# A graph network's source buckets padded to 256 rows instead of 512, four blocks to a unit; the rank product reads its ranks from PSUM

### Which function is being tuned?

```python
def _L1_gnn_ref(h, edge_index, adj_v, deg_v, W, b, deg_coeff, coeff_param, scale_param):
    Wh = h @ W + b                                # 12500 x 64
    row, col = (edge_index[0], edge_index[1])     # row = src, col = dst (edges are sorted by dst)
    sc = jax.nn.softplus(deg_coeff[0] * deg_v + deg_coeff[1])
    Wr = Wh[row]
    Wc = Wh[col]
    dot = jnp.sum(Wr * Wc, axis=-1)
    nr = jnp.sqrt(jnp.sum(Wr * Wr, axis=-1))
    nc = jnp.sqrt(jnp.sum(Wc * Wc, axis=-1))
    sim = dot / jnp.maximum(nr * nc, EPS)
    sim_pos = jax.nn.relu(sim)
    sim_neg = -jax.nn.relu(-sim)
    base = adj_v * sc * (row != col)
    prop_pos = jax.ops.segment_sum((base * sim_pos)[:, None] * Wc, row, num_segments=n_nodes)
    prop_neg = jax.ops.segment_sum((base * sim_neg)[:, None] * Wc, row, num_segments=n_nodes)
    coeff = jax.nn.softmax(coeff_param)
    return jax.nn.softplus(scale_param) * (coeff[0] * prop_pos + coeff[1] * prop_neg + coeff[2] * Wh)
```

### What does the change do?

A block (now a "part") has 256 rows, two 128-row columns, and a unit has four of them. Each bucket is padded to a multiple of 256 rows. The number of units is worked out from the sizes: 248 before, 224 after, still of 1024 rows. The additions to H are four of 128x64 a unit, not two, each of them waited for; the register loads are 8 each two units on both engines. The bucket table has 7 columns of 128, not 4. In the rank stage the product reads the counts from PSUM, where it read ScalarE's copy; the wait for the product of the group before moves from ScalarE's copy to TensorE's first matmul into that bank.

```diff
-UNIT = 2 * COLS
+PARTS = 4
+PART = 2 * P
+UNIT = PARTS * PART
 NU = 8
-UNITS = -(-(EP // COLS + NT) // (2 * NU)) * NU
+UNITS = -(-(EP // PART + NT) // (PARTS * NU)) * NU
+IDS = UNITS * PARTS // P
...
-        bucket_units = bucket_d.rearrange("(u a p j) f -> u p a (j f)", a=2, p=P, j=TILES)
+        bucket_units = bucket_d.rearrange("(u q p j) f -> u p q (j f)", q=PARTS, p=P, j=2)
...
                             pe.wait_ge(s_reached[1], done(0, h, buf, 1))
+                        if buf or not at_start(h):
+                            pe.wait_ge(s_ranked[k], done(0, h, buf, 1))
                         pe.matmul(ps_rank[k][:, 0:CB], last_row, reached[:, 1 - k], start=True, stop=False)
...
-                if buf % NB == 0:
-                    pe.wait_ge(s_halves, 1)
+                if buf % 2 == 0:
+                    pe.wait_ge(s_parts, 1)
                     buckets[:] = nc.values_load_multi_w_load_instructions(
-                        bucket_at[0:1, 0, ds(h * (2 * NU) + 2 * buf, 2 * NB)], engines=(mybir.EngineType.PE,),
+                        bucket_at[0:1, 0, ds(h * (PARTS * NU) + PARTS * buf, 2 * PARTS)], engines=(mybir.EngineType.PE,),
...
-                for a in range(2):
-                    for j in range(TILES):
-                        mm = pe.matmul(summed[buf % 2][:, a], onehot[:, buf % NB, a * TILES + j],
-                                       w_msg[:, buf % 2, a * TILES + j], start=j == 0, stop=j == TILES - 1)
+                for k in range(SLOTS):
+                    mm = pe.matmul(summed[buf % 2][:, k // 2], onehot[:, buf % NB, k], w_msg[:, buf % 2, k],
+                                   start=k % 2 == 0, stop=k % 2 == 1)
...
                     act.wait_ge(s_below[k], done(0, h, buf))
-                    act.wait_ge(s_ranked[k], done(0, h, buf, 1))
                     nc.scalar.copy(reached[:, k], ranks_now[:, 0:CB]).then_inc(s_reached[k], 1)
...
                         dve.wait_ge(s_reached[k], done(0, i, buf))
                         dve.wait_ge(s_hot, done(1, i, buf))
-                        v.tensor_tensor(ranks[:, k], reached[:, k], hot[:, buf % 2, k * CB:(k + 1) * CB],
+                        v.tensor_tensor(ranks[:, k], (ps_pos, ps_out)[k][:, 0:CB], hot[:, buf % 2, k * CB:(k + 1) * CB],
                                         ALU.mult).then_inc(s_ranked[k], 1)
...
                     homes[:] = nc.values_load_multi_w_load_instructions(
-                        bucket_at[0:1, 1, ds(h * (2 * NU) + 2 * buf, 4)], engines=(mybir.EngineType.DVE,), min_val=0,
+                        bucket_at[0:1, 1, ds(h * (PARTS * NU) + PARTS * buf, 2 * PARTS)], engines=(mybir.EngineType.DVE,), min_val=0,
...
-                for a in range(2):
-                    home = H[:, ds(homes[2 * (buf % 2) + a], D)]
-                    add = v.tensor_tensor(home, home, summed[buf % 2][:, a], ALU.add)
-                    if a == 0:
+                for q in range(PARTS):
+                    home = H[:, ds(homes[PARTS * (buf % 2) + q], D)]
+                    add = v.tensor_tensor(home, home, summed[buf % 2][:, q], ALU.add)
+                    if q < PARTS - 1:
                         then(add)
                 add.then_inc(s_hadd, 1)
```

More of the change, by code:

```diff
@@ L69 @@
 assert GROUPS % NB == 0 and NT % (2 * CH) == 0 and SEARCH * SEARCH == EP and N > (P - 1) * NT
+assert IDS * P == UNITS * PARTS and IDS <= 2 * TILES
 assert BCLEARS * ZB * P == BROWS * RW and BCLEARS >= TRIPS and PAD_HALF <= ZW >= ZI and NU == 2 * NB
@@ L148, in gnn @@
         lane = sb("lane", [P, P])
-        half_i = sb("half_i", [P, TILES], I32)
-        half_id = sb("half_id", [P, TILES])
+        part_i = sb("part_i", [P, IDS], I32)
+        part_id = sb("part_id", [P, IDS])
         ones_b = sb("ones_b", [P, P], BF16)
@@ L154, in gnn @@
         row_of = sb("row_of", [P, GROUPS * SLOTS], BF16)
-        half_bucket = sb("half_bucket", [P, TILES])
-        bucket_at = sb("bucket_at", [1, 2, COLS], I32)
+        part_bucket = sb("part_bucket", [P, IDS])
         w_dst = sb("w_dst", [P, 2, 2, P])
@@ L189, in gnn @@
         attr = sb("attr", [2 * DA + 1, NB, COLS])
+        bucket_at = attr[0:1].rearrange("p b c -> p (b c)")[:, 0:2 * UNITS * PARTS].bitcast(I32).rearrange(
+            "p (k n) -> p k n", k=2)
         G = sb("G", [P, NB, SLOTS * D])
@@ L243, in gnn @@
         onehot = tile(NB, SLOTS, P)
-        rows = [t.rearrange("p (a c) -> p a c", a=2) for t in (
+        rows = [t.rearrange("p (q c) -> p q c", q=PARTS) for t in (
             *(whole[:].rearrange("p b c -> p (b c)")[:, k * 2 * TILES * RW:(k + 1) * 2 * TILES * RW]
@@ L311, in gnn @@
         s_prefix = sem("bucket_starts_ready")
-        s_halves = sem("half_buckets_ready")
+        s_parts = sem("part_buckets_ready")
         s_whsq = sem("wh_squares_ready")
@@ L587, in load_unit @@
                     sp.wait_ge(s_wm, udone(h, buf, NU))
-                load(rows[buf], bucket_units[ds(h * NU + buf, 1)].rearrange("u p a c -> p (u a) c"), s_unit[buf])
+                load(rows[buf], bucket_units[ds(h * NU + buf, 1)].rearrange("u p q c -> p (u q) c"), s_unit[buf])
             pipeline(sp, (load_unit, 0), n=NU, trips=UTRIPS)
@@ L612, in _ @@
             pool.iota(lane_i, pattern=[[1, P]], base=0, channel_multiplier=0).then_inc(s_pool, 1)
-            pool.iota(half_i[:], pattern=[[P, TILES]], base=0, channel_multiplier=1).then_inc(s_pool, 1)
+            pool.iota(part_i[:], pattern=[[P, IDS]], base=0, channel_multiplier=1).then_inc(s_pool, 1)
             def wait(s, value):
@@ L791, in _ @@
             pe.wait_ge(s_whc, cdone(0, CP - 1, 1))
-            for c in range(TILES):
-                mm = pe.transpose(ps_out[:, c * P:(c + 1) * P], half_bucket[:, c:c + 1].to_broadcast([P, P]), ident[:])
+            for c in range(IDS):
+                to = (ps_out, ps_pos)[c // TILES]
+                mm = pe.transpose(to[:, c % TILES * P:(c % TILES + 1) * P], part_bucket[:, c:c + 1].to_broadcast([P, P]),
+                                  ident[:])
             mm.then_inc(s_bxs, 1)
@@ L805, in rank @@
                             pe.wait_ge(s_reached[1], done(0, h, buf, 1))
+                        if buf or not at_start(h):
+                            pe.wait_ge(s_ranked[k], done(0, h, buf, 1))
                         pe.matmul(ps_rank[k][:, 0:CB], last_row, reached[:, 1 - k], start=True, stop=False)
                     else:
-                        pe.wait_ge(s_halves, 2)
+                        pe.wait_ge(s_parts, 2)
                         pe.matmul(ps_rank[k][:, 0:CB], last_row, flat_base, start=True, stop=False)
@@ L825, in _ @@
             turned_ps = ps_gv.rearrange("p b k (t e) -> p b (k t) e", e=P)
-            summed = [t[:, 0:2 * D].rearrange("p (a f) -> p a f", a=2) for t in (ps_pos, ps_out)]
+            summed = [t[:, 0:PARTS * D].rearrange("p (q f) -> p q f", q=PARTS) for t in (ps_pos, ps_out)]
             def turn_marks(h, buf):
@@ L847, in pick @@
                 pe.wait_ge(s_dotted, udone(h, buf, 1))
-                for a in range(2):
-                    for j in range(TILES):
-                        mm = pe.matmul(ps_two[:, a, j * (D + 1):(j + 1) * (D + 1)], onehot_t[:, buf % 2, a * TILES + j],
-                                       wh_flat[:, ds(buckets[2 * (buf % NB) + a], D + 1)], start=True, stop=True)
+                for k in range(SLOTS):
+                    col = k % TILES * (D + 1)
+                    mm = pe.matmul(ps_two[:, k // TILES, col:col + D + 1], onehot_t[:, buf % 2, k],
+                                   wh_flat[:, ds(buckets[PARTS * (buf % 2) + k // 2], D + 1)], start=True, stop=True)
                 mm.then_inc(s_wr, 1)
@@ L993, in make_marks @@
                 act.wait_ge(s_outs, udone(h, buf, NB))
-                row_now = rows[buf].rearrange("p a (j f) -> p (a j) f", f=RW)[:, :, ROW_AT]
+                row_now = rows[buf].rearrange("p q (j f) -> p (q j) f", f=RW)[:, :, ROW_AT]
                 for k in range(SLOTS):
@@ L1049, in _ @@
             then(v.tensor_copy(lane[:], lane_i))
-            then(v.tensor_copy(half_id[:], half_i[:]))
+            then(v.tensor_copy(part_id[:], part_i[:]))
             then(v.tensor_tensor(upto[:], ones[:], before[:], ALU.subtract))
@@ L1196, in start_buckets @@
                 counts = ps_pos[:, 0:CB].rearrange("p (c t) -> p c t", t=NT)
-                total_, halves_, ends, starts, junk_ = (prefix[:, k] for k in range(5))
+                total_, parts_, ends, starts, junk_ = (prefix[:, k] for k in range(5))
                 then(v.tensor_reduce(total_, counts.rearrange("p c t -> p t c"), AX.X, ALU.add))
[L1199 to L1204, removed]
+                then(v.tensor_scalar(parts_, total_, float(PART - 1), 1.0 / PART, ALU.add, ALU.mult))
+                then(v.tensor_scalar(parts_, parts_, 0.5 / PART - 0.5, MAGIC, ALU.add, ALU.add))
+                then(v.tensor_scalar(parts_, parts_, MAGIC, None, ALU.subtract))
```

(23 more changed lines are left out.)

### What does the profiler show before the change?

How to read it: one execution, slowest core, us unless ns; L and a number is a source line. 1 busy time by engine, 2 the same in 40 slices (tenths; PEclk the granted TensorE clock), 3 DMA queues, 4 the chain that set the end, 5 groups by cost and what they waited for, 6 DMA issues and landing times. The chain is left out here.

```text
span 9542.2 us, 103602 instructions
## 1 busy us (share of the span) xinstructions
PE 5786.5 (61%) x22770; PEld 3523.9 (37%) x22771; DVE 4591.7 (48%) x10612; ACT 3302.7 (35%) x6385; POOL 5109.5 (54%) x5308
## 2 busy tenths in 40 slices
PE   0068888888830777777777524444444444499997
PEld 0033433434310333333333222222222222299997
DVE  2545555555532333333333344444444444477777
ACT  0023333333310333333333211111111111299996
POOL 5666666666656666666666555566666566500000
PEclk9978878787865777777777755555555555599998
DMA  8233343333431333333333201111111111122221
GB/s 329 75 106 115 115 122 115 116 118 118 119 116 47 83 87 89 88 88 88 88 88 88 65 27 56 51 52 53 51 53 52 52 52 53 46 60 59 60 59 49
DMA packets 561658, 798.11 MB, mean 84 GB/s; under 512 B 162634, under 2 KB 306890, under 8 KB 553386
## 3 DMA queue, kind: packets, MB, share of 16 engines
q1 hardware_dynamic: 371944, 482.15, 16.4%
q0 software_dynamic: 172640, 195.75, 8.5%
q10 hardware_dynamic: 16994, 119.45, 3.1%
HBM read 497.93 MB, written 298.87 MB: 84 GB/s over the span
## 5 line engine op out<-in xcount | busy, mean ns | idle before, releaser
L692 POOL DMA_INDIRECT rows_by_src_bucket<-arena,put_idx x1568 | 1541.1, 983 | 1003.2 <-DVE arena L1345 550.7
L624 POOL DMA_INDIRECT G<-h_rows,src_idx x1568 | 1483.1, 946 | 847.0 <-issue 453.6
L624 POOL DMA_INDIRECT G<-in_x,src_idx x1470 | 1396.1, 950 | 809.6 <-issue 428.0
L1166 DVE TENSOR_TENSOR_SCAN xd_t<-same,xd_t,ps_two 128x512 f32<-128x512 bf16 x588 | 748.8, 1273 | 1184.5 <-remote 1034.0
L741 PE MATMUL ps_gv<-attr,w_attr 65*128 65x512 f32 x1568 | 1101.6, 841 | 205.1 <-issue 149.1
L723 PE MATMUL ps_two<-ident,inj 128*128 128x128 f32 x2352 | 462.1, 331 | 1172.7 <-DMA inj<-first_edge_rows 640.9
L744 PE MATMUL ps_gv<-arena,w_src 128*128 128x512 f32 x1568 | 1033.3, 796 | 0.0
L806 PE MATMUL ps_pos<-arena 128*128 128x392 f32 x390 | 317.9, 918 | 1028.3 <-DVE arena L1189 716.9
L921 ACT COPY arena<-ps_out 128x512 f32<-128x512 f32 x392 | 230.6, 588 | 1883.8 <-remote 1474.7
L1228 DVE TENSOR_SCALAR arena<-ps_gv 128x512 f32<-128x512 f32 x392 | 266.5, 680 | 1228.0 <-remote 575.7
L723 PEld LDWEIGHTS ps_two<-ident,inj 128*128 128x128 f32 x2352 | 355.7, 173 | 1342.5 <-issue 731.7
(11 more groups left out here) (222 smaller groups left out, 10307.7 us busy)
## 6 DMA issues: line engine op xcount, KB each, us to landing
inj<-first_edge_rows SPq DMA_DIRECT2D x588, 256.0 KB
running_sums<-arena SPq DMA_DIRECT2D x392, 256.0 KB
same<-same_dst SPq DMA_DIRECT2D x1176, 64.0 KB
rows_by_src_bucket<-zeros ACTq DMA_DIRECT2D x62, 1072.0 KB
first_edge_rows<-zeros ACTq DMA_DIRECT2D x56, 896.0 KB
attr<-in_attr_t SPq DMA_DIRECT2D x392, 128.0 KB
G<-h_rows,src_idx POOLq DMA_INDIRECT x1568
rows_by_src_bucket<-arena,put_idx POOLq DMA_INDIRECT x1568
```

The costliest lines, as they stand in the source:

```text
L624: pool.indirect_dma_start(out_, None, table_in, bass.IndirectOffsetOnAxis(ap=index, axis=0)).then_inc(s, 16)
L692: pool.indirect_dma_start(bucket_d, bass.IndirectOffsetOnAxis(ap=put_idx[:, buf, k:k + 1], axis=0), put[:, buf, k], None).then_inc(s_added ...
L1166: v.tensor_tensor_scan(xd_t[:, buf % 2], same[:, buf], ps_inj, xd_t[:, 1 - buf % 2, COLS - 1:COLS], ALU.mult, ALU.add).then_inc(s_scan, 1)
```

### How long did it take before?

| what | before |
|---|---|
| median of 3 runs | 9548.54 us |
| the profiled execution, its own time | 9543.91 us |
| its span | 9542.2 us |
| rank and unit stage, with what stands between them | about 6000 to 9460 us of the span |
| 8800 to 9400 us (600 us): PE busy | 586.13 us |
| same stretch: ACT busy | 579.44 us |
| same stretch: DVE busy | 477.38 us |
| same stretch: granted TensorE clock | 1.00 |
| 6100 to 8600 us (2500 us): POOL busy | 1345.81 us |
| same stretch: PE, DVE, ACT busy | 1171.89, 1198.16, 649.38 us |

### Did it help?

The kernel now needs 1.4% more time.

The changed kernel took 9690.15 us, the median of 7 runs (9678.53 to 9702.57), against 9551.49 us for the kernel before (8 runs). The ratio is 1.0143, 95% interval 1.0132 to 1.0154: 139 us slower. The forecast was 9525 us, with a range up to 9575.

The account below looks back on a forecast made before the run. The prediction took a two-unit chain of waits through TensorE's picks, VectorE's weighing and additions, and TensorE's sum as the unit stage's bound: 111 us saved, slower pace leaving 15 us, taken as 23 us off, giving 9525 us (9465 to 9575).

Parts of the forecast that it names:

- 24 units fewer, 111 us at the same pace: Unit stage: 224 units instead of 248 at an unchanged 4.62 us each would take 111 us off.
- The pace won't hold: Unit stage: added additions (0.68 us) and VectorE loads (0.34 us) lengthen the two-unit chain from 9.2 to 10.0 to 10.2 us.
- the old path: Unit stage: chain from a unit's picks through VectorE's weighing and additions to H into TensorE's sum, closing over two units.
- TensorE's own loads: Unit stage: TensorE's register loads, coming twice as often, add 0.2 to 0.4 us to the two-unit chain.
- A unit at 5.05 us, times 224: Unit stage: 224 units at about 5.05 us each take 1131 us, 15 us less than before.
- Some additions may hide behind TensorE's matmuls: Unit stage: additions partly hidden behind running matmuls, so the forecast takes 23 us off, the upper part of the gain.
- The other side: Unit stage: nothing hides, 1.4 us more a pair, 5.3 us a unit, kernel 9590 us; chance of slower 0.19.
- The PSUM read is worth nothing: Rank stage: the product takes 0.57 us and still follows ScalarE's copy, so changing its source should gain nothing.

### Why was the prediction wrong?

What caused the outcome: the changed kernel is 139 us slower mainly because its unit stage takes 123 us more. That is the sum of three terms: 24 units fewer (-111 us), a longer chain of work on VectorE (+127 us), and a lower clock of TensorE, which now waits for VectorE (+107 us). The last was measured by filling TensorE's waits with transposes that nobody needs: the granted clock went from 0.88 to 1.00, and the kernel from 1.0143 to 1.0036 of the kernel before. The lengths of the stage, each from one profile:

| step | unit stage |
|---|---|
| kernel before, 248 units | 1137.5 us |
| kernel before, only 224 units run | 1026.4 us (-111) |
| changed kernel, four additions and twice the loads, TensorE's waits filled with idle transposes, clock 1.00 | 1153.6 us (+127) |
| changed kernel as it is, clock 0.88 | 1260.8 us (+107) |

- *24 units fewer, 111 us at the same pace.* Right: with only 224 units run, the kernel before lost 111 us of the stage, and the whole kernel 1.21%.
- *The pace won't hold, since two more additions (0.68 us) and four more loads (0.34 us) lengthen a chain of 9.2 us for two units to 10.0 to 10.2 us.* The sum came out at full clock, where two units took 10.20 us, but in part by luck. The forecast kept the old path, through TensorE's picks and sum and ScalarE, with one set of additions in two units. The trace shows a path on VectorE alone, with both sets: four more additions of 0.35 us are 1.4 us, eight loads where there were four add 0.26 us, and some 0.75 us of VectorE's waits for the other engines are gone (an estimate from the idle times before its instructions in the old trace, 0.41 and 0.20 us for ScalarE and 0.14 us for the picks). 9.22 + 1.4 + 0.26 - 0.75 gives 10.1 us, close to the 10.20 us measured. TensorE's own loads, 0.2 to 0.4 us in the forecast, are not on that path. With the clock held at 1.00 by the filling the stage took 1153.6 us, or 5.15 us a unit, where the forecast had 5.05 and 1131 us.
- *A unit at 5.05 us, times 224.* This is the step that failed most. It took the lengths of TensorE's instructions from a stage in which the engine was 97.7% busy at a granted clock of 1.00, and used them for a stage in which it would wait for VectorE before most of its sums. With those waits (up to 1.4 us each between 8850 and 9400 us, TensorE 91% busy) the clock fell to a mean of 0.88, a sum took 3.67 us in the slow stretches in place of 2.00, and the mean unit took 5.63 us. Filling the waits, with nothing else changed, brought the clock to 1.00 and 107 us of the stage back. No term of the sum stood for it. It is the largest error and not the only one: even with the clock back at 1.00 the kernel took 1.0036 of the time before, some 9586 us where the kernel before takes 9551, which is over the top of the range (9575).
- *Some additions may hide behind TensorE's matmuls, so 23 us come off rather than 15.* Wrong. VectorE was the limit: at full clock the chain ran from additions to weighing to additions with no wait for another engine, and there was nothing to hide behind.
- *The other side, 5.3 us a unit if both engines' loads and the additions cost in full.* It pointed the right way, but by the wrong cause, and 5.3 is still short of 5.63.
- *The PSUM read is worth nothing, as the product takes the same time and still follows ScalarE's copy.* The product took 567 ns from PSUM against 569 ns from SBUF. But put alone into the kernel before, the read and its moved wait measured 1.0016 (1.0003 to 1.0029), so a cost of some 15 us is likelier than none. Where it arises stays open: rank stages scatter between 2501 and 2532 us from profile to profile. Padding alone, with the product reading ScalarE's copy as before, measured 1.0136 (1.0108 to 1.0164), close to the full change's 1.0143.

Loads and additions can't be priced one by one from the runs. Against 1026.4 us for 224 units at the old cost, the doubled loads with two additions left out made 1061.7 us, +35. Four additions with the loads as before made 1127.9 us, +102, at a clock of 0.96; but there two additions in a row went to the same columns and took 0.20 us a unit less, some 45 us. Both together made 1260.8 us, +234. That is 98 us beyond the sum of the two. With the 45 us counted in, at most some 50 us of it come only when both parts are there, and no run measures that share by itself. What the runs do show is that the clock is 0.96 to 0.99 with either part relieved, and 0.88 with both in full.

15 us of the 139 us lie outside the unit stage. They may well be the PSUM read. Taking for each kernel the difference of its median to the kernel before on the same chip, less the difference of their unit stages, the five kernels with the read have 12 to 22 us over (15 the changed one, 13 with the filling, 18 with two additions left out, 12 with the loads as before, 22 with the read alone); the two without it have 1 us (padding alone) and -7 us (224 units). Each such number carries the scatter of its runs and of one profile, so this points to the read and doesn't prove it. In the two profiles themselves the first layer's gathers took 2245 us after and 2205 us before; kernels with the changed layout had 2188 to 2254 us there, so that difference is scatter.

### What carries over to other kernels?

Where TensorE is just kept busy, a change that moves the limit to another engine can cost twice, as it did here (127 and 107 us): the new chain's own length, and TensorE's clock, which slows its work in the next stretch. So work out who limits the stage after the change, not only how long the chain gets, and if TensorE would wait at every step, read its durations at the lower clock too. Finer blocks save padding but multiply the steps that are paid per block (here two additions of 0.35 us and a register load twice as long); they pay only where the engine that takes those steps has the room, and VectorE, 80% busy by the profile before the change, had almost none: more than half of the rest was gaps between its own dependent steps, and only some 0.75 us of 9.2 us were waits for other engines. So count the gaps with the work when you ask what an engine can still take.

### What was not expected of the hardware?

- Idle transposes of 0.14 to 0.17 us each, four a unit, in the waits of an engine that was 91% busy, raised the granted clock from 0.88 to 1.00 and brought the ratio to the kernel before from 1.0143 to 1.0036.
- Waits of 0.3 to 1.4 us before most sums were enough to lose it; between 8850 and 9400 us no single wait of TensorE for an addition was longer. The kernel without the doubled loads, its waits at most 1.0 us and TensorE 94% busy, kept 0.96; the one without two of the additions, at most 0.8 us and 95% busy, kept 0.99.
- Eight register loads on VectorE took 0.60 us against 0.34 us for four, 65 ns for each further one, and the profile counts none of it as busy. Four passed unseen behind a product of 0.69 us that was still running; eight held the next addition up by 0.26 us.
- Two dependent additions to the same columns of H started 0.26 us apart, to different columns 0.35 us: each new column number takes an operation of 46 ns on VectorE's sequencer.
